# Two stages of a transformer block joined: gated MLP, choice of experts and gated experts in one software pipeline

## The chip, the cores and the metric

The kernel is one program on one core of a Trainium2 chip. The metric is the device time of the program in microseconds. The core has a matrix engine (TensorE, PE in the profile), VectorE (DVE), ScalarE (ACT), GpSimd (POOL) and SyncE (SP), which run in parallel and meet at semaphores.

## The reference, cut to what matters

Two layers of attention, cross attention or a filter, and a feed-forward part, on x of 4096 tokens by 256, all in float32. The change touches the feed-forward part of the first layer alone, which is the sum of a gated MLP and of a choice of 8 of 1024 experts for each of 4 heads:

```python
q = (hidden_states @ Wq).reshape(b, t, 2, H, RET // 2)
sim = jnp.einsum('btphn,hkpn->pbthk', q, keys)
sc, ix = jax.lax.top_k(sim, KPH)
...
scores, pk = jax.lax.top_k(all_sc, KPH)
idx = jnp.take_along_axis(all_ix, pk, axis=-1)
de = down_embed[idx]
ue = up_embed[idx]
w = jnp.einsum('btd,bthkd->bthk', hidden_states, de)
w = jax.nn.silu(w) * jax.nn.softmax(scores, axis=-1)
experts_states = jnp.einsum('bthk,bthkd->btd', w, ue)
mlp = jax.nn.silu(hidden_states @ Wg + bg) * (hidden_states @ Wu + bu) @ Wd + bd
return mlp + experts_states
```

KPH is 8, H is 4, there are 64 keys for each half of an index and 1024 experts, and the MLP has 1024 hidden units. An index is 64 times the first key plus the second, so 16 of the first 64 keys span the experts (NX = 16, NK = 64 in the kernel).

## The kernel before, in words

The tokens lie in 32 tiles (NT) of 128 tokens; four tiles (TPC) are a chunk of 512 columns (CH), of which there are eight (NC). `X` is the activation by tokens, `XT` its transpose. The feed-forward part is two functions, each a block of its own with a barrier of all engines behind it.

`mlp_gates` (L805) has 64 hidden steps, one for each chunk and each 128 hidden units f. A step is two products (`pg`, `pu`, L862), `Silu` of the first on ACT (L918), and product with the other on DVE (L935), which writes `h` in the room of the tile `early`. `pg`, `pu`, `sg` and `psim` have two buffers (DEPTH = 2), so PE may be two steps ahead. Behind every second step stands `similar` (L873), the 512 key scores of one tile; DVE takes the eight best of each of 8 lists (`lists`, L943), adds them in pairs (`pairs`, L951) and takes the eight best sums of each head (`pick`, L959), and ACT keeps the scores in `sim` (L904, L906). Behind every other second step stands `output` (L883), one tile of the MLP's result, a chunk late; DVE adds two of them at a time to `X` (L967). GpSimd adds the bias `bd` to `X` at the stage's start (L845). At its end one `Exp`, one sum and one `Ln` for all 32 tiles make `shift`, the logarithm of each softmax's denominator.

`peer_experts` (L1008) then goes through the 32 tiles. For each of 4 heads DVE forms the 16 x 64 sums of scores (`pair_sums`, L1064), ACT takes `Exp` with `shift` as a bias by rows (L1050), and DVE keeps those at or above the threshold (`gate`, L1076). DVE adds the second head's gates to the first's (L1082) and sets the rest of a row so that it sums to the number of heads (L1089, L1093). The three gate tiles that are left (`SUMS` = 3) are transposed by products with the identity that add up in PSUM (`turn`, L1153). PE projects the tile on all experts (`project`, L1139), ACT takes `Silu` (L1055, with a table load of its own, and one back to `Exp` on L1050), DVE multiplies it with the transposed gates (`weigh`, L1101), PE multiplies that with `up` (`combine`, L1163), and DVE adds the result to `X` (L1106).

The order of the instructions of each engine is written out by hand in loops over the tiles. No planner is at work.

Of the kernel before, what the change touches and what calls it, by code (L numbers as in the profile page):

```python
# [16 lines left out]
P = 128  # L17
B, S, D = 4, 1024, 256
N = B * S
NT = N // P  # L20
# [784 lines left out]
def mlp_gates(nc, weights, landed, LOADS, room, X, XT, sim, thr, shift, next_loads, next_landed):  # L805


    FT = FF // P
    SIM = 2 * NH * NK
    XW = NH * NX  # L810
    with ExitStack() as ctx:
        m = Mem(nc, ctx)
        wg, wu, wd, bg, bu, bd, wq_t, keys = weights
        h = room[:, :, :].rearrange("p k (f c) -> p k f c", f=FT)
        sg = m.sb("sg", [P, DEPTH, CH])
# [3 lines left out]
        picks = m.sb("picks", [P, NT, NH, TOPK])  # L819
        z = m.sb("z_g", [P, NT, NH])  # L820
        logz = m.sb("logz", [P, NT, NH])
        warm = m.sb("warm_m", [P, 1])
        pg = m.ps("pg", [P, DEPTH, CH])
        pu = m.ps("pu", [P, DEPTH, CH])
        po = m.ps("po_m", [P, 2, 2, D])
        psim = m.ps("psim", [P, DEPTH, SIM])
        g_ready, u_ready, sg_ready, h_ready = m.sem("g_ready"), m.sem("u_ready"), m.sem("sg_ready"), m.sem("h_ready_m")
        o_ready, added, biased = m.sem("o_ready_m"), m.sem("added_m"), m.sem("biased_m")
        pw_ready, w_ready = m.sem("pw_ready_g"), m.sem("w_ready_g")
        sim_ready, sim_kept = m.sem("sim_ready"), m.sem("sim_kept")  # L830
        best_ready, sums_ready, picked = m.sem("best_ready"), m.sem("sums_ready"), m.sem("picked")
        tail, exp_ready, log_ready = m.sem("tail_g"), m.sem("exp_ready_g"), m.sem("log_ready_g")
        block = ctx.enter_context(nc.Block())

        @block.sync
        def _(sp):
            for dst, src in next_loads:
                sp.dma_start(dst, src).then_inc(next_landed, 16)
# [9 lines left out]
        def _(pe):  # L848
            def fold_keys():
                for k in range(DT):  # L850
                    for g in range(SIM // P):
                        mm = pe.matmul(psim[:, k, g * P:(g + 1) * P], wq_t[:, g, k * P:(k + 1) * P], keys[:, g, :],
                                       start=True, stop=True)
                mm.then_inc(pw_ready, 1)

            def hidden(c, f):
                n = c * FT + f
                if n >= DEPTH:
                    pe.wait_ge(h_ready, n - DEPTH + 1)
                for w, dst, done in ((wg, pg, g_ready), (wu, pu, u_ready)):  # L860
                    for k in range(DT):
                        mm = pe.matmul(dst[:, f % DEPTH, :], w[:, k, f * P:(f + 1) * P], XT[:, k, c * CH:(c + 1) * CH],  # L862
                                       start=(k == 0), stop=(k == DT - 1))
                    mm.then_inc(done, 1)

            def similar(i):
                if i == 0:
                    pe.wait_ge(w_ready, 1)
                if i >= DEPTH:
                    pe.wait_ge(best_ready, i - DEPTH + 1)  # L870
                    pe.wait_ge(sim_kept, i - DEPTH + 1)
                for k in range(DT):
                    mm = pe.matmul(psim[:, i % DEPTH, :], XT[:, k, i * P:(i + 1) * P], wsim[:, k, :],  # L873
# [3 lines left out]
            def output(c, t):  # L877
                if t == 0:
                    pe.wait_ge(h_ready, (c + 1) * FT)
                if t % 2 == 0 and c:  # L880
                    pe.wait_ge(added, (c - 1) * 2 + t // 2 + 1)
                for f in range(FT):
                    mm = pe.matmul(po[:, t // 2, t % 2, :], h[:, c % DEPTH, f, t * P:(t + 1) * P], wd[:, f, :],  # L883
                                   start=(f == 0), stop=(f == FT - 1))
                if t % 2 == 1:
                    mm.then_inc(o_ready, 1)
# [3 lines left out]
            for c in range(NC):  # L890
                for f in range(FT):
                    hidden(c, f)
                    if f % 2 == 0:
                        similar(c * TPC + f // 2)
                    elif c:
                        output(c - 1, f // 2)
            for t in range(TPC):
                output(NC - 1, t)

        @block.scalar  # L900
        def _(act):
            def keep_similar(i):
                act.wait_ge(best_ready, i + 1)
                act.copy(sim[:, i, 0:XW].rearrange("p (h x) -> p h x", h=NH),  # L904
                         psim[:, i % DEPTH, 0:NH * NK].rearrange("p (h x) -> p h x", h=NH)[:, :, 0:NX])
                act.copy(sim[:, i, XW:], psim[:, i % DEPTH, NH * NK:]).then_inc(sim_kept, 1)  # L906

            act.wait_ge(landed, 16 * LOADS)
            act.wait_ge(pw_ready, 1)
            act.copy(wsim[:, :, :], psim[:, :, :]).then_inc(w_ready, 1)  # L910
            act.activation(warm[:, :], bg[:, 0:1], ACT.Silu)
            for c in range(NC):
                for f in range(FT):
                    n = c * FT + f
                    act.wait_ge(g_ready, n + 1)
                    if n >= DEPTH:
                        act.wait_ge(h_ready, n - DEPTH + 1)
                    act.activation(sg[:, f % DEPTH, :], pg[:, f % DEPTH, :], ACT.Silu, bias=bg[:, f:f + 1]).then_inc(sg_ready, 1)  # L918
                    if f % 2 == 0 and n:
                        keep_similar(c * TPC + f // 2 - 1)  # L920
            keep_similar(NT - 1)
            act.wait_ge(tail, 1)
            act.activation(picks[:, :, :, :], picks[:, :, :, :], ACT.Exp).then_inc(exp_ready, 1)
            act.wait_ge(tail, 2)
            act.activation(logz[:, :, :], z[:, :, :], ACT.Ln).then_inc(log_ready, 1)

        @block.vector
        def _(dve):
            def hidden(c, f):
                n = c * FT + f  # L930
                dve.wait_ge(u_ready, n + 1)
                dve.wait_ge(sg_ready, n + 1)
                if f == 0 and c >= DEPTH:
                    dve.wait_ge(o_ready, (c - DEPTH + 1) * 2)
                dve.scalar_tensor_tensor(h[:, c % DEPTH, f, :], pu[:, f % DEPTH, :], bu[:, f:f + 1], sg[:, f % DEPTH, :],  # L935
                                         ALU.add, ALU.mult).then_inc(h_ready, 1)

            def lists(i):
# [3 lines left out]
                for g in range(2 * NH):  # L942
                    last = dve.max(best[:, i % DEPTH, g, :], psim[:, i % DEPTH, g * NK:(g + 1) * NK])  # L943
# [12 lines left out]
            def pick(i):  # L956
                dve.wait_ge(sums_ready, i + 1)
                for h in range(NH):
                    last = dve.max(picks[:, i, h, :], sums[:, i % DEPTH, h, :])  # L959
                last.then_inc(picked, 1)  # L960

            def add(c, pair):
                j = c * 2 + pair
                dve.wait_ge(o_ready, j + 1)
                dve.wait_ge(biased, j + 1)
                x = X[:, 2 * j:2 * j + 2, :]
                dve.tensor_tensor(x, po[:, pair, :, :], x, ALU.add).then_inc(added, 1)  # L967

            dve.wait_ge(landed, 16 * LOADS)
            for c in range(NC):  # L970
                for f in range(FT):
                    hidden(c, f)
                    if f % 2 == 1:
                        i = c * TPC + f // 2
                        lists(i)
                        if i:
                            pick(i - 1)
                        pairs(i)
                    elif f == 0 and c >= 2:
                        add(c - 2, 1)  # L980
                    elif f == 4 and c:
# [1638 lines left out]
```

## Time and profile before

| | us |
|---|---|
| median of 3 runs (range) | 2714.09 (2709.71 to 2716.16) |
| the profiled execution, its time | 2711.37 |
| its span, first to last instruction | 2709.3 |
| PE busy, share of the span | 2508.7, 93% |
| DVE busy | 1753.1, 65% |
| ACT busy | 1343.2, 50% |
| POOL busy | 333.3, 12% |

The mean granted clock of TensorE is 0.967 of full speed. Busy times are averages over stages with different limits. A timeline row gives the start of a group of equal instructions, the time from the first one's start to the last one's end, the engine, line, operation, tiles and shapes, and how many there are (x). An instruction may begin before the one ahead of it has ended, so the distance of two starts says what one occupies, its duration what a waiting engine sees.

### The profile page before, as it was taken

How to read it: one execution, taken by the hardware profiler on the slowest of the kernel's cores; microseconds unless marked ns; L12 is line 12 of the kernel's file. 1: busy time of each engine (PE TensorE's matmuls, PEld its weight loads, DVE VectorE, ACT ScalarE, POOL GpSimd, SP SyncE). 2: the span in 40 equal slices, each digit the busy share in tenths (PEclk: the TensorE clock that was granted, in tenths of full speed). 3: DMA queues.
4: the chain of work that ended last, by engine and by line, in shares of the span. 5: the costliest groups of instructions: out<-in, count | busy, mean ns of one | idle time of the engine just before them, and what ended most of it. 6: DMA issues, size and time to landing. Idle time of an engine off the chain costs nothing. (4 is left out here: it accounts for less than half of the span.)

```text
span 2709.3 us, 53308 instructions
## 1 busy us (share of the span) xinstructions
PE 2508.7 (93%) x22674; PEld 1582.9 (58%) x22674; DVE 1753.1 (65%) x2931; ACT 1343.2 (50%) x2196; POOL 333.3 (12%) x191
## 2 busy tenths in 40 slices
PE   6999999999998989999999999988979798888887
PEld 4522222222222655555579999977445687878785
DVE  1878888888881654323359999983779344545455
ACT  3477777777777651111136666653222243434343
POOL 4300000000000031000000000000204434242420
PEclk8999999999999989999999999989989699999998
DMA  6542313232201100000000000010011223232320
GB/s 174 146 59 25 48 25 45 28 40 32 25 1 30 49 32 0 1 1 0 1 1 1 1 1 1 1 37 1 0 55 73 91 66 100 77 100 80 96 81 18
DMA packets 84963, 111.19 MB, mean 41 GB/s; under 512 B 19060, under 2 KB 67831, under 8 KB 82167
## 3 DMA queue, kind: packets, MB, share of 16 engines
q1 hardware_dynamic: 84726, 107.79, 16.8%
q8 instruction: 179, 2.93, 0.5%
q14 instruction: 58, 0.47, 0.1%
HBM read 82.19 MB, written 25.17 MB: 40 GB/s over the span
## 5 line engine op out<-in xcount | busy, mean ns | idle before, releaser
L418 DVE TENSOR_REDUCE top<-scores 128x1 f32<-128x1024 f32 x512 | 602.7, 1218 | 120.4 <-PE scores L254 120.2
L401 ACT ACTIVATE XT<-front 128x512 f32<-128x512 f32 x1024 | 552.8, 600 | 155.2 <-PE front L265 142.6
L254 PE MATMUL scores<-ks,qs 96*128 96x512 bf16 x1024 | 342.8, 382 | 17.5 <-DMA ks<-k_parts 12.6
L265 PE MATMUL front<-qs,ks 99*128 99x512 bf16 x1024 | 347.8, 384 | 10.5 <-DMA qs<-top_rows 6.0
L265 PEld LDWEIGHTS front<-qs,ks 99*128 99x128 bf16 x1024 | 97.6, 97 | 326.7 <-ACT XT L401 238.1
L1050 ACT ACTIVATE early<-early,shift 128x1024 f32<-128x1024 f32 x128 | 147.1, 1149 | 142.4 <-DVE early L1064 142.0
L935 DVE SCALAR_TENSOR_TENSOR early<-pu,bu,sg 128x512 f32<-128x512 f32 x64 | 48.0, 751 | 258.9 <-PE pu L862 258.9
L918 ACT ACTIVATE sg<-pg,bg 128x512 f32<-128x512 f32 x64 | 44.0, 687 | 309.1 <-PE pg L862 309.1
L1153 PE MATMUL pgt<-ident,spare 128*128 128x128 f32 x1536 | 186.6, 279 | 6.7 <-DVE spare L1082 5.0
L1153 PEld LDWEIGHTS pgt<-ident,spare 128*128 128x128 f32 x1536 | 180.6, 193 | 14.1 <-DVE spare L1093 7.2
L254 PEld LDWEIGHTS scores<-ks,qs 96*128 96x128 bf16 x1024 | 100.2, 98 | 113.5 <-DMA ks<-k_parts 13.0
L1064 DVE TENSOR_TENSOR early<-sim 128x1024 f32<-128x1024 f32 x128 | 156.3, 1222 | 2.3
L2028 POOL TENSOR_SCALAR xb<-hot_d,own_k 128x1024 f32<-128x1024 f32 x32 | 121.2, 3788 | 151.0 <-DMA hot_d<-kept_xt 149.5
L274 PE MATMUL front<-XT 128*32 128x512 f32 x960 | 127.8, 605 | 0.0
L2094 PE MATMUL ring_s<-ohu,expert_slot 128*64 128x128 f32 x2048 | 119.0, 279 | 9.5 <-ACT XT L2259 3.7
L1280 POOL TENSOR_TENSOR X<-X,Z 128x1024 f32<-128x1024 f32 x8 | 18.5, 2351 | 874.5 <-ACT Z L1535 874.5
L2094 PEld LDWEIGHTS ring_s<-ohu,expert_slot 128*64 128x64 f32 x2048 | 115.9, 141 | 12.2 <-ACT XT L2259 4.4
L1076 DVE SCALAR_TENSOR_TENSOR spare<-early,thr 128x1024 f32<-128x1024 f32 x96 | 122.8, 1279 | 0.1
L782 POOL TENSOR_SCALAR X<-X,rstd_t,shift_t 128x256 f32<-128x256 f32 x32 | 17.3, 554 | 849.2 <-DVE shift_t L688 849.2
L1139 PE MATMUL pw_e<-XT,spare 128*128 128x128 f32 x1024 | 119.6, 275 | 1.6 <-PEq L50 1.6
L862 PE MATMUL pg<-XT,spare 128*128 128x512 f32 x256 | 120.7, 593 | 0.0
L862 PE MATMUL pu<-XT,spare 128*128 128x512 f32 x256 | 120.3, 592 | 0.0
(320 smaller groups left out, 4179.1 us busy)
## 6 DMA issues: line engine op xcount, KB each, us to landing
qs<-q_parts SPq DMA_DIRECT2D x96, 128.0 KB, 5.7
ks<-k_parts SPq DMA_DIRECT2D x96, 128.0 KB, 6.2
expert_slot<-in_b_up SPq DMA_DIRECT2D x4, 2048.0 KB, 8.2
expert_slot<-in_a_up SPq DMA_DIRECT2D x4, 2048.0 KB, 10.5
hot_d<-kept_xt SPq DMA_DIRECT2D x128, 64.0 KB, 2.1
expert_slot<-in_route_down SPq DMA_DIRECT2D x4, 2048.0 KB, 11.4
q_parts<-spare SPq DMA_DIRECT2D x16, 384.0 KB, 2.9
k_parts<-spare SPq DMA_DIRECT2D x16, 384.0 KB, 3.0
```

Of the source, the lines that this page charges most:

```text
L254: mm = pe.matmul(scores[:, slot, half * CH:(half + 1) * CH], qs[0:STACK, u % SLOTS, h, q * P:(q + 1) * P], ks[0:STACK, u % SLOTS, h, half ...
L265: pe.matmul(scores_t[:, n % BANKS, :], ks[0:ROWS, u % SLOTS, h, kb * P:(kb + 1) * P], qs[0:ROWS, u % SLOTS, h, qh * CH:(qh + 1) * CH], sta ...
L274: mm = pe.matmul(acc[h * 32:(h + 1) * 32, :], v_of(u // NG * KB + kb, (u % NG * HG + h) * (HD + 1), 2 * HD), probs[:, t % DEPTH, h, :], st ...
L401: act.activation(probs[:, t % DEPTH, h, :], scores_t[:, n % BANKS, :], ACT.Exp, scale=float(HD) ** -0.5).then_inc(probs_ready, 1)
L418: dve.tensor_reduce(top[:, n % TOPS:n % TOPS + 1], scores[:, slot, :], AX.X, ALU.max).then_inc(job_read, 1)
L862: mm = pe.matmul(dst[:, f % DEPTH, :], w[:, k, f * P:(f + 1) * P], XT[:, k, c * CH:(c + 1) * CH], start=(k == 0), stop=(k == DT - 1))
L1050: act.activation(expd[:, n % DEPTH, :], both[:, n % DEPTH, :], ACT.Exp, bias=shift[:, i, h:h + 1]).then_inc(exp_ready, 1)
L1064: dve.tensor_tensor(both[:, n % DEPTH, :].rearrange("p (x y) -> p x y", x=NX), xk.unsqueeze(2).to_broadcast([P, NX, NK]), yk.unsqueeze(1). ...
L1076: dve.scalar_tensor_tensor(dst, both[:, n % DEPTH, :], thr[:, i, h:h + 1], expd[:, n % DEPTH, :], ALU.is_ge, ALU.mult, accum_out=taken[:, ...
L1153: mm = pe.matmul(pg[:, i % DEPTH, e, :], gates[:, i % DEPTH, part, e * P:(e + 1) * P], ident[:, :], start=(part == 0 and e % 4 == 0), stop ...
L2028: pool.tensor_scalar(xb[:, :, k * W1 + part * 8:k * W1 + part * 8 + 8], xs[:, :, :, :].rearrange("p q t n -> p n (q t)"), own[:, k:k + 1], ...
L2094: mm = pe.matmul(ring[r2 * W2:(r2 + 1) * W2, g % RING, f * P:(f + 1) * P], slots[phase][:, i * PER_BANK + f, :], ohu[:, r2, phase, :], sta ...
```

## The change

`mlp_gates` and `peer_experts` become one function, `feed_forward`, with one loop of 37 iterations on each engine. Iteration i does the MLP's two hidden steps and the choice of experts of tile i, and the experts' part of tile j = i - 4 (LAG = TPC); ACT and DVE prepare the sums and `Exp` of tile k = j + 1 one iteration ahead of its gates.

- `pg`, `pu`, `sg`, `psim`, the transposed gates, `pw`, `act_t`, `both` and `expd` now have one buffer each (the last two one for each head).
- DVE adds all four heads' gates in place (`add_gates` twice, `add_heads`), so that one tile is left to transpose, by `pe.transpose` in place of products that add up.
- The sums of one head (head 3) are made by ACT, in 16 `Identity` operations of 64 columns with a bias by rows (`own_sums`).
- `output` leaves its PSUM sum open and `combine` closes it, so that one addition to `X` for each tile takes the place of two.
- The `Exp` and `Ln` of the denominators run for each pair of tiles (`logs`) instead of once.

The diff, cut to its core (what is not shown sets up tiles and semaphores, or is moved unchanged):

```diff
 PE
+            def hidden(i, half):
+                n = 2 * i + half
...
+                if n:
+                    pe.wait_ge(h_ready, n)
                 for w, dst, done in ((wg, pg, g_ready), (wu, pu, u_ready)):
...
+            def turn(j):
+                pe.wait_ge(gates_ready, j + 1)
+                if j:
+                    pe.wait_ge(weighted_ready, j)
+                for e in range(ET):
+                    mm = pe.transpose(pt[:, e, :], gates[:, e * P:(e + 1) * P], ident[:, :])
+                mm.then_inc(turned, 1)
+
+            def output(j):
+                pe.wait_ge(h_ready, (j // TPC + 1) * FT)
+                if j:
+                    pe.wait_ge(added, j)
...
+            def combine(j):
+                pe.wait_ge(weighted_ready, j + 1)
+                for e in range(ET):
+                    mm = pe.matmul(po[:, 0:D], weighted[:, e, :], up[:, e, :], start=False, stop=(e == ET - 1))
+                mm.then_inc(o_ready, 1)
...
+            for i in range(NT + LAG + 1):
+                j = i - LAG
+                if i < NT:
+                    hidden(i, 0)
+                if j >= 1:
+                    combine(j - 1)
+                if 0 <= j < NT:
+                    project(j)
+                if i < NT:
+                    hidden(i, 1)
+                    similar(i)
+                if 0 <= j < NT:
+                    turn(j)
+                    output(j)
 ACT
+            def own_sums(k):
+                act.wait_ge(sim_kept, k + 1)
+                if k:
+                    act.wait_ge(add_ready, 3 * k - 1)
+                s = k % RING
+                for x in range(NX):
+                    last = act.activation(both[:, OWN, x * NK:(x + 1) * NK], sim[:, s, XW + OWN * NK:XW + (OWN + 1) * NK],
+                                          ACT.Identity, bias=sim[:, s, OWN * NX + x:OWN * NX + x + 1])
+                last.then_inc(own_ready, 1)
+
+            def powers_of(k):
+                act.wait_ge(shift_ready, k // 2 + 1)
+                for n, head in enumerate(ORDER):
...
+                    if k:
+                        act.wait_ge(gate_ready, (k - 1) * NH + n + 1)
+                    act.activation(expd[:, head, :], both[:, head, :], ACT.Exp,
+                                   bias=shift[:, k % KEPT, head:head + 1]).then_inc(exp_ready, 1)
...
+            def logs(pair):
+                act.wait_ge(powers_ready, pair + 1)
+                act.activation(powers[:, :, :], powers[:, :, :], ACT.Exp).then_inc(exp_powers, 1)
+                act.wait_ge(z_ready, pair + 1)
+                act.activation(logz[:, :], z[:, :], ACT.Ln).then_inc(log_ready, 1)
...
+            for i in range(NT + LAG):
+                j, k = i - LAG, i - LAG + 1
+                if i < NT:
+                    hidden(i, 0)
+                if 0 <= k < NT:
+                    own_sums(k)
+                if 0 <= j:
+                    act.wait_ge(w_ready, j + 1)
+                    if j:
+                        act.wait_ge(weighted_ready, j)
+                    act.activation(act_t[:, :, :], pw[:, :, :], ACT.Silu).then_inc(act_ready, 1)
+                if i < NT:
+                    hidden(i, 1)
+                if 0 <= k < NT:
+                    powers_of(k)
+                if i < NT:
+                    keep_similar(i)
+                if i and i % 2 == 0 and i <= NT:
+                    logs(i // 2 - 1)
 DVE
+            def add_gates(j, to, other):
+                dve.wait_ge(gate_ready, j * NH + other + 1)
+                dve.tensor_tensor(both[:, to, :], both[:, to, :], both[:, other, :], ALU.add).then_inc(add_ready, 1)
+
+            def add_heads(j):
...
+                dve.scalar_tensor_tensor(gates[:, :], both[:, 0, :], 1.0, both[:, 2, :], ALU.mult, ALU.add,
+                                         accum_out=taken[:, :]).then_inc(add_ready, 1)
...
+            for i in range(NT + LAG + 1):
+                j, k = i - LAG, i - LAG + 1
+                gating, summing = 0 <= j < NT, 0 <= k < NT
+                odd = i % 2 == 1 and 3 <= i <= NT + 1
+                if gating:
+                    gate(j, 0)
+                if odd:
+                    total(i // 2 - 1)
+                if gating:
+                    gate(j, 1)
+                if odd:
+                    shifts(i // 2 - 1)
+                if i < NT:
+                    hidden(i, 0)
+                if gating:
+                    add_gates(j, 0, 1)
+                    gate(j, 2)
+                if summing:
+                    if k:
+                        dve.wait_ge(add_ready, 3 * k - 2)
+                    dve.wait_ge(sim_kept, k + 1)
+                    pair_sums(k, 1)
+                if j >= 1:
+                    add(j - 1)
+                if gating:
+                    gate(j, 3)
+                    add_gates(j, 2, 3)
+                    add_heads(j)
+                    add_rest(j)
+                if summing:
+                    pair_sums(k, 0)
+                    pair_sums(k, 2)
+                if i < NT:
+                    hidden(i, 1)
+                    lists(i)
+                if 1 <= i <= NT:
+                    pick(i - 1)
+                if i < NT:
+                    pairs(i)
+                if i and i % 2 == 0 and i <= NT:
+                    below_best(i // 2 - 1)
+                if gating:
+                    weigh(j)
```

## Rows read from the trace of the kernel before

**Rows 1.** Windows: MLP stage, expert stage, everything behind; columns in the first line.

```profile
core 0: us, PE busy (x) PEld busy (x) DVE busy (x) ACT busy (x) POOL busy (x), PEclk, DMA share, GB/s
1005.10:1396.00 390.90, 389.25 (x1168) 222.43 (x1169) 126.32 (x501) 62.45 (x136) 19.64 (x16) 0.99 0.02 6
1396.00:1812.50 416.50, 406.97 (x3072) 387.36 (x3072) 402.75 (x513) 262.07 (x225) 0.00 (x0) 0.99 0.00 1
1812.50:2709.30 896.80, 766.43 (x13430) 615.56 (x13430) 497.47 (x994) 315.77 (x525) 243.69 (x97) 0.92 0.21 66
```

**Rows 2.** Timeline, PE in the MLP stage: start us, us, engine, line, op, tiles, count.

```profile
1064.06 3.62 PE L883 MATMUL po_m<-spare,early 128*128 128x256 f32 x16
...
1070.95 1.88 PE L873 MATMUL psim<-wsim,XT 128*128 128x512 f32 x4
...
1072.67 1.88 PE L862 MATMUL pg<-XT,spare 128*128 128x512 f32 x4
...
1076.10 3.62 PE L883 MATMUL po_m<-spare,early 128*128 128x256 f32 x16
```

**Rows 3.** Timeline, one tile of the expert stage, all engines.

```profile
1602.61 3.65 PEld L1139 LDWEIGHTS pw_e<-XT,spare 128*128 128x128 f32 x32
...
1609.03 1.28 ACT L1055 ACT_TABLE_LOAD   x1
1609.54 3.76 PEld L1153 LDWEIGHTS pgt<-ident,spare 128*128 128x128 f32 x32
...
1610.21 1.22 DVE L1064 TENSOR_TENSOR early<-sim 128x1024 f32<-128x1024 f32 x1
1610.33 1.02 ACT L1055 ACTIVATE early<-pw_e 128x1024 f32<-128x1024 f32 x1
1611.36 0.42 DVE L1106 TENSOR_TENSOR X<-po_e,X 128x256 f32<-128x256 f32 x1
1611.37 1.28 ACT L1050 ACT_TABLE_LOAD   x1
1611.69 1.28 DVE L1076 SCALAR_TENSOR_TENSOR spare<-early,thr 128x1024 f32<-128x1024 f32 x1
1612.66 1.15 ACT L1050 ACTIVATE early<-early,shift 128x1024 f32<-128x1024 f32 x1
...
1622.25 3.76 PEld L1153 LDWEIGHTS pgt<-ident,spare 128*128 128x128 f32 x32
```

**Rows 4.** Timeline, start of the MLP stage.

```profile
1005.19 19.64 POOL L845 TENSOR_TENSOR X<-X,bd 128x512 f32<-128x512 f32 x16 [2.67 <-POOLq L50]
...
1008.75 2.25 PE L862 MATMUL pg<-XT,spare 128*128 128x512 f32 x4
...
1019.74 5.38 DVE L951 TENSOR_TENSOR sums<-best 128x256 f32<-128x256 f32 x1
```

**Rows 5.** Timeline, last instruction of the expert stage.

```profile
1811.00 0.42 DVE L1106 TENSOR_TENSOR X<-po_e,X 128x256 f32<-128x256 f32 x1 [3.81 <-PE po_e L1163]
```

**Rows 6.** Timeline, eight transposes of the cross attention.

```profile
969.76 1.04 PE L584 MATMUL pt_t<-ident,X 128*128 128x128 f32 x8
```

**Rows 7.** Timeline, DVE and ACT in the MLP stage.

```profile
1064.27 0.75 DVE L935 SCALAR_TENSOR_TENSOR early<-pu,bu,sg 128x512 f32<-128x512 f32 x1 [4.40 <-PE pu L862]
1064.93 1.14 DVE L943 MAX8 best<-psim 128x8 f32<-128x64 f32 x8
...
1066.49 0.41 DVE L951 TENSOR_TENSOR sums<-best 128x256 f32<-128x256 f32 x1
...
1069.43 0.69 ACT L918 ACTIVATE sg<-pg,bg 128x512 f32<-128x512 f32 x1 [6.20 <-PE pg L862]
...
1070.11 0.39 ACT L906 COPY sim<-psim 128x256 f32<-128x256 f32 x1
```

**Rows 8.** Timeline, four ACT operations with two column operands, and the next.

```profile
1830.61 2.08 ACT L1464 ACTIVATE X<-X,shift_0f,rstd_0f 128x256 f32<-128x256 f32 x4 [0.44 <-DVE shift_0f L1569]
1832.60 0.56 ACT L1471 COPY XT<-pa 128x512 f32<-128x512 f32 x1
```

**Rows 9.** Timeline, tail of the MLP stage: ACT's load between Exp and Ln.

```profile
1383.36 1.28 ACT L925 ACT_TABLE_LOAD   x1
```

More of the change, by code:

```diff
@@ L818, in mlp_gates @@
         sums = m.sb("sums", [P, DEPTH, NH, TOPK * TOPK])
[L819 to L826 removed]
+        sim = m.sb("sim", [P, RING, XW + NH * NK])
+        picks = m.sb("picks", [P, KEPT, NH, TOPK])
@@ L874, in similar, with project @@
                                    start=(k == 0), stop=(k == DT - 1))
                 mm.then_inc(sim_ready, 1)
[L877 to L881, printed above, removed]
-                for f in range(FT):
[L883 to L886, printed above, removed]
+            def project(j):
+                if j == 0:
+                    pe.wait_ge(e_landed, 16 * len(e_loads))
+                else:
+                    pe.wait_ge(act_ready, j)
+                for e in range(ET):
+                    for k in range(DT):
+                        mm = pe.matmul(pw[:, e, :], down[:, k, e * P:(e + 1) * P], XT[:, k, j * P:(j + 1) * P],
+                                       start=(k == 0), stop=(k == DT - 1))
+                mm.then_inc(w_ready, 1)
@@ L888, in _ @@
+            def combine(j):
+                pe.wait_ge(weighted_ready, j + 1)
+                for e in range(ET):
+                    mm = pe.matmul(po[:, 0:D], weighted[:, e, :], up[:, e, :], start=False, stop=(e == ET - 1))
+                mm.then_inc(o_ready, 1)
             pe.wait_ge(landed, 16 * LOADS)
             fold_keys()
[L890 to L896, printed above, removed]
@@ L908, in _ @@
             act.wait_ge(landed, 16 * LOADS)
-            act.wait_ge(pw_ready, 1)
-            act.copy(wsim[:, :, :], psim[:, :, :]).then_inc(w_ready, 1)
+            act.wait_ge(fold_ready, 1)
+            act.copy(wsim[:, :, :], fold[:, :, :]).then_inc(fold_kept, 1)
             act.activation(warm[:, :], bg[:, 0:1], ACT.Silu)
[L912 to L920, printed above, removed]
@@ L957, in pick @@
                 dve.wait_ge(sums_ready, i + 1)
-                for h in range(NH):
-                    last = dve.max(picks[:, i, h, :], sums[:, i % DEPTH, h, :])
+                for head in range(NH):
+                    last = dve.max(picks[:, i % KEPT, head, :], sums[:, i % DEPTH, head, :])
                 last.then_inc(picked, 1)
[L962 to L981, printed above, removed]
-                        add(c - 1, 0)
```

339 lines of the change are left out of this document (129 added, 210 removed).

## The prediction, as put on record before the changed kernel ran

> **What bounds the kernel now.** I read the windows first, to see what each of the two stages costs and which engine fills it, then one tile of each stage in the timeline. In the windows [rows 1] the MLP stage has PE busy 389 of 391 us and DVE and ACT far from it; the expert stage has PE busy 407 and DVE 403 of 416.5. The granted clock is 0.99 in both, so 2.4 GHz nearly throughout. What stands behind, 897 us, the change doesn't touch.
>
> In the MLP stage one tile takes 1076.10 - 1064.06 = 12.04 us of PE [rows 2]: two hidden steps of 3.43 (1072.67 to 1076.10), `similar` 1.72 (1070.95 to 1072.67), and so 3.46 for `output`. DVE and ACT wait for it. In the expert stage the same instruction comes back after 1622.25 - 1609.54 = 12.71 us [rows 3]. There PE has `project` and `combine`, 6.93 (1602.61 to 1609.54), and the rest, 5.78, for 24 products with the identity. DVE starts its next instruction as soon as the last is over, so DVE is the bound by a little. The sum is 24.75 us a tile, 792 for 32 tiles; from 1005.19 [rows 4] to the last addition's end, 1811.42 [rows 5], it is 806.2, so 14 are filling and draining.
>
> **PE after the change.** It keeps 12.04 + 6.93. The 5.78 of products with the identity go, and eight transposes come: eight of them take (1.04 - 0.27)/7 x 8 = 0.88 [rows 6], where 0.27 is an estimate of one's duration that moves the sum by under 0.1. PE: 19.85 us a tile, about 20.1 with the hand-offs at `combine` and at the hidden step. That alone would save 32 x 4.7 = 150 us if nothing else were in the way.
>
> **DVE after the change.** By distance of starts, a 1024-column sum takes 1.15 (1610.21 to 1611.36), a small addition 0.33, a gate at most 1.28, `weigh` the same as a sum [rows 3]; a hidden step's product 0.66, and lists with picks 1.56, pairs 0.41 [rows 7]. Per tile: three `pair_sums` instead of four 3.45, four gates 5.1, `add_gates` twice 2.4, `add_heads` with its accumulator 1.3, the rest of the row 0.25 (estimate), `weigh` 1.2, addition 0.33, two hidden products 1.35, lists, picks and pairs 2.0, small operations of the pair 0.25. That is 17.6, below PE. DVE is not the bound by its busy time.
>
> **ACT after the change.** Two `Silu` of 512 columns at 0.69 [rows 7]; `Silu` of `pw` 1.02; four `Exp` of 1.15 each from start to end [rows 3], 4.3 in all if they overlap by 0.09 as the ACT operations of [rows 8] do (0.585 long by 2.08 - 3 x 0.497, 0.497 apart), 4.6 if not; the copies of `sim` 0.5, from 0.39 for 256 columns [rows 7] and an estimated 0.1 ahead. Table loads of 1.28: one to `Exp`, one back to `Silu`, as now [rows 3], and one to `Ln` for each pair of tiles. That the last is needed is shown by the load between `Exp` and `Ln` [rows 9].
>
> The 16 `Identity` of 64 columns are not in this trace. Nearest is the ACT operation of 256 columns with two column operands, 0.497 apart [rows 8]. From above 0.33: its 0.497 less 192 columns at 0.86 ns, the slope from 0.39 for 256 columns [rows 7] to the 1.15 for 1024 of an `Exp` [rows 3] less an operand's 0.1. From below 0.13, by taking both operands away at 0.1 each (a `Silu` of 512 with one takes 0.69, and 0.39 + 256 x 0.86 ns is 0.61, so 0.08 to 0.1). They have one operand: 0.23, so 16 x 0.23 and the end of the last, 3.8 us. I take this value because the nearest row has the same operation and differs by one operand and its columns. Ends: 2.2 and 5.4.
>
> **The ring that sets the time.** With one buffer for each head, ACT and DVE take turns. Start with `own_sums` at time 0; it needs the second `add_gates` of the tile before. ACT: `own_sums` 3.8, `Silu` of `pw` 1.02, `Silu` of the second hidden step 0.69, load 1.28, `Exp` 4.3, copies 0.5, load 1.28, `Silu` of the next first hidden step 0.69, hand-offs 0.1: 13.7. DVE then can't go on before this last `Silu`: hidden product 0.67, `add_gates` 1.15, gate 1.28, `pair_sums` 1.15, addition 0.33, gate 1.32 with its hand-off, `add_gates` 1.26: 7.1, and the next `own_sums` starts. That makes 20.8 us. What DVE has besides (the rest of its adding 1.5, two `pair_sums` 2.3, hidden product, lists, pairs, `weigh` until 9.4, two gates until 12.0) lies beside ACT's 13.7, with 1.7 to spare; if the cover went, those two gates would cost 2.5. After an even i, `logs` puts the small `Exp`, a load and `Ln` into ACT's part, 0.1 + 1.28 + 0.2 = 1.6; DVE's `total` waits for that `Exp` with both gates behind it, which still end ahead of the `Silu`. So 22.4 in every second iteration.
>
> What is queued behind the added waits: behind ACT's wait ahead of `own_sums` stand both `Silu`, all `Exp` and the copies, and DVE's next gates and its hidden product wait for those; behind DVE's wait for the first `Silu` stands its whole chain. PE is ahead of this ring: `turn` waits for `gates_ready` at 1.5, `output` ends at 5.9, the hidden step waits for `h_ready` at 6.2, `combine` for `weigh` at 9.4, `project` ends at 16.6, hidden step and `similar` at 21.8, and the next `turn` is due at 22.3. PE has 0.5 to 2 us to spare.
>
> **The sum.** Start: the first product comes at 1008.75 [rows 4]. With one buffer a hidden step in the first three iterations costs 3.43 and a wait of 1.1 for `Silu`'s and DVE's ends; iteration 9.7, and 10.2 and 12.1 for the first two, since the product's start is slow and DVE's `pairs` is held until 1025.1 as now [rows 4] (it ends with GpSimd's 19.64 us; the old buffers hide this). So iteration 3 starts at 1040.7. Then nothing overlaps: `lists` ends at 1042.0, copies 0.5, three loads 3.9, `Exp`, `Ln` and `Silu` 1.1: 1047.5; `own_sums`, `Silu`, load, `Exp`, copies, load and `Silu` 12.6: 1060.1; DVE's 7.1: 1067.2. From there 27 turns of the ring to i = 31, 14 of 22.4 and 13 of 20.8: 584. Behind it the hidden steps are gone and DVE's own chain is longer than ACT's: 18.1 for the first (9.4 until `weigh` is over, then all of the gating at the prices above), 19.7 for the next, where `total` and `shifts` hold the second gate until `Exp` and `Ln` with their loads are over, 17.5 without these, 16.3 without a `pair_sums`, and 8.0 for the last `weigh`, `combine` (3.4) and addition: 79.6. End: 1067.2 + 584 + 79.6 = 1730.8, against 1811.4. That saves 80.6 us. The loads of the experts' weights are issued first thing, as now, and are wanted only at i = 4, some 50 us later; SP and GpSimd have nothing else queued. One barrier less is in the noise. The profiled execution's own time is 2711.4, so 2630.8; the median of the runs is 2.7 higher, so **2633**.
>
> **Two rules weighed.** The load to `Ln` stands in a row [rows 9]. The Trainium skill (ScalarE: Activation LUTs, Table sets: the hidden batching unit) names a set that holds both `exp` and `ln`. By that the load would go, and the sum would be 14 x 1.28 = 18 us lower; here the trace disagrees, the set in use had to be changed.
>
> The other is on a switch of tables. ACT is busy with a load for 1.28 and `Silu` starts 1.30 after the load did; `Exp` starts 1.29 after the next load [rows 3]. The Trainium skill (ScalarE: Activation LUTs, What ACT_TABLE_LOAD costs) adds a drain of 1.38 to each load, 2.66 for a switch. By that rule five switches for two tiles would cost 2.5 x 1.38 x 28 = 97 us more, and the kernel would be slower, near 2730.
>
> **The rivals.**
> - PE takes over as the bound. If the `Identity` cost 0.13 each, the ring is 19.2 and 20.8, and PE's 20.1 decides in the plain iterations: 553 instead of 584, near **2602**. For it: the small copy-like operations on ACT overlap well. Against: a column operand has a price.
> - ACT dearer: `Identity` at 0.33 and `Exp` at 4.6 make the ring 1.9 longer: 27 x 1.9 = 51, near **2684**. A clock at 0.92, as in the last window [rows 1], gives PE 21.7 and adds less than that.
> - The cover fails: `Exp` of the first head comes too late, or a wait I took as met isn't, and two gates move into the ring: 27 x 2.5 = 68, near **2701**.
> - Slower: ACT's small operations don't shrink with their columns. At the 0.497 of [rows 8] each, `own_sums` takes 8.0 instead of 3.8: 28 x 4.2 = 118, near **2751**. It decides from 80.6/28 = 2.9 us a tile more, 0.42 each. Against it: ACT needs 0.39 for 256 columns and 0.69 for 512, so columns are paid for.
> - Slower: a switch costs twice its load: 2.5 x 1.28 x 28 = 90 us, near **2723**. Against it: the starts 1.30 and 1.29 behind the loads [rows 3].
> - The change doesn't do what it says, and the stages take turns instead of overlapping: a period at or over 24.75, no gain. PE's chain above speaks against it.
>
> **How the numbers follow.** Forecast 0.50 (its own range 2615 to 2655), PE the bound 0.12, ACT dearer 0.22, the cover fails 0.06, both slower ones 0.07 together, no gain 0.03. A measurement of this kernel can tell about 0.2% from no change, 5.4 us. Faster: 0.90; same 0.03; slower 0.07. The range reaches from the PE-bound case to the failed cover: 2598 to 2702.
>
> **What would show it.** In the profile after: the time between two `own_sums` of one tile and the next alternates near 20.8 and 22.4; the 16 `Identity` take 3.8 us; ACT stands idle once per iteration, ahead of them, waiting for DVE's `add_gates`, and never for PE; DVE waits for ACT's `Silu` of the first hidden step; PE waits at `turn` or at `combine`; eight transposes take 0.9; no load is longer than 1.3. It is wrong if ACT waits for PE, if DVE has no idle time, if PE runs without gaps, or if the period is over 24.75.

## The result, and the profile after

| | before | after |
|---|---|---|
| median (range) | 2713.18 us (2709.71 to 2716.16, 4 runs) | 2624.02 us (2620.90 to 2625.82, 4 runs) |
| the profiled execution, its time and span | 2711.37, 2709.3 | 2625.82, 2623.9 |

The ratio is 0.9673, with a 95% interval of 0.9658 to 0.9687: the change makes the kernel 89 us faster. 2633 was forecast, in a range of 2598 to 2702.

The page's first part, of the changed kernel:

```profile
PE 2376.2 (91%) x21394; PEld 1437.5 (55%) x21394; DVE 1777.0 (68%) x2894; ACT 1477.1 (56%) x2753; POOL 333.4 (13%) x191
```

PE is busy 132 us less, DVE 24 more and ACT 134 more. The windows over the joined stage (its filling, the full loop, the four last tiles) and over everything behind; they answer to [rows 1]:

```profile
core 0: us, PE busy (x) PEld busy (x) DVE busy (x) ACT busy (x) POOL busy (x), PEclk, DMA share, GB/s
1005.10:1066.00 60.90, 50.50 (x138) 25.20 (x138) 25.89 (x68) 26.41 (x49) 19.63 (x16) 0.88 0.11 35
1066.00:1630.00 564.00, 536.48 (x2422) 371.28 (x2422) 452.85 (x802) 370.54 (x756) 0.00 (x0) 1.00 0.00 1
1630.00:1727.00 97.00, 74.62 (x384) 61.80 (x383) 73.79 (x108) 62.10 (x115) 0.00 (x0) 0.91 0.00 1
1727.00:2623.90 896.90, 767.01 (x13456) 620.37 (x13454) 497.81 (x995) 315.97 (x525) 243.73 (x97) 0.93 0.21 66
```

The full loop has TensorE granted at 1.00 and busy 536 of 564 us. PE was filled before as well [rows 1], 24.75 us a tile in the two stages together; now it has 19.85 us of work a tile, by the prediction's terms, and 5% of gaps.

One turn of the ring on ACT, from the timeline, in an iteration with `logs`. It starts with the 16 small `Identity` (L980), then come `Silu` of `pw`, `Silu` of the hidden step, and the loads around `Exp` and `Ln`:

```profile
1412.62 3.93 ACT L980 ACTIVATE both<-sim 128x64 f32<-128x64 f32 x16 [7.18 <-DVE both L1110]
1416.46 1.00 ACT L1025 ACTIVATE act_t<-pw_e 128x1024 f32<-128x1024 f32 x1
1417.37 0.67 ACT L972 ACTIVATE sg<-pg,bg 128x512 f32<-128x512 f32 x1
1418.05 1.28 ACT L993 ACT_TABLE_LOAD   x1
1419.35 4.27 ACT L993 ACTIVATE expd<-both,shift 128x1024 f32<-128x1024 f32 x4
...
1424.15 1.28 ACT L1009 ACT_TABLE_LOAD   x1
...
1425.67 1.28 ACT L972 ACT_TABLE_LOAD   x1
1426.97 0.69 ACT L972 ACTIVATE sg<-pg,bg 128x512 f32<-128x512 f32 x1
1434.85 3.93 ACT L980 ACTIVATE both<-sim 128x64 f32<-128x64 f32 x16 [7.20 <-DVE both L1110]
```

The same on DVE: `total` waits 0.93 for the small `Exp`, the hidden product waits 1.90 for `Silu`, and the second `add_gates` (L1110) ends when the next `Identity` start:

```profile
1424.16 0.22 DVE L1087 TENSOR_REDUCE z_g<-powers 128x8 f32<-128x64 f32 x1 [0.93 <-ACT powers L1007]
...
1427.76 0.75 DVE L1044 SCALAR_TENSOR_TENSOR early<-pu,bu,sg 128x512 f32<-128x512 f32 x1 [1.90 <-ACT sg L972]
...
1433.53 1.22 DVE L1110 TENSOR_TENSOR both<-both 128x1024 f32<-128x1024 f32 x1
```

And on PE, the transposes (L928) of two tiles, `output` (L937) and the hidden step between:

```profile
1414.13 1.08 PE L928 MATMUL pgt<-ident,gates 128*128 128x128 f32 x8
1415.04 3.62 PE L937 MATMUL po_m<-spare,early 128*128 128x256 f32 x16
...
1418.94 1.98 PE L897 MATMUL pg<-XT,spare 128*128 128x512 f32 x4 [0.28 <-DVE early L1044]
...
1436.33 1.09 PE L928 MATMUL pgt<-ident,gates 128*128 128x128 f32 x8 [1.51 <-DVE gates L1122]
```

From 1412.62 to 1434.85 is 22.23 us; the turn before it, without `logs`, began at 1392.10 and takes 20.52. ACT has one long pause in a turn, and DVE short ones in which it waits for `Silu`. PE's waits are short: 1.51 at the transposes in every second tile, and about 0.3 at the hidden step in every tile. Who waited for whom, summed over 1100 to 1600 us (us, times, longest):

```profile
ACT both L980 <- DVE both L1110: 165.4, 23, 7.2
DVE early L1044 <- ACT sg L972: 75.6, 41, 2.2
PE pg L897 <- DVE early L1044: 6.9, 23, 0.6
```

ACT's 7.2 us in each of 23 turns is DVE's part of the ring. ACT waits for PE nowhere in these turns.

The last instructions of the stage answer to [rows 5]:

```profile
1722.74 1.97 PE L928 MATMUL pgt<-ident,gates 128*128 128x128 f32 x8 [3.14 <-DVE gates L1122]
...
1724.50 4.45 PE L937 MATMUL po_m<-spare,early 128*128 128x256 f32 x16
...
1728.78 3.62 PE L944 MATMUL po_m<-up,weighted 128*128 128x256 f32 x16
1732.44 0.42 DVE L1134 TENSOR_TENSOR X<-po_m,X 128x256 f32<-128x256 f32 x1 [6.47 <-PE po_m L944]
```

### The profile page after: what moved, and what is told of

Its sections match the earlier page's. It is cut to its first block and busy times, and to the rows that moved or that the text cites. A ratio compares the mean times of both kernels' runs of the same rounds, so it can differ in the third digit from the quotient of the medians.

```text
span 2623.9 us, 51315 instructions
## 1 busy us (share of the span) xinstructions
PE 2376.2 (91%) x21394; PEld 1437.5 (55%) x21394; DVE 1777.0 (68%) x2894; ACT 1477.1 (56%) x2753; POOL 333.4 (13%) x191
## 5 line engine op out<-in xcount | busy, mean ns | idle before, releaser
L980 ACT ACTIVATE both<-sim 128x64 f32<-128x64 f32 x512 | 125.8, 334 | 220.6 <-DVE both L1110 220.6
L1105 DVE SCALAR_TENSOR_TENSOR both<-both,picks,expd 128x1024 f32<-128x1024 f32 x128 | 162.5, 1281 | 3.5 <-ACT expd L993 3.5
L897 PE MATMUL pg<-XT,spare 128*128 128x512 f32 x256 | 126.3, 616 | 16.9 <-DVE early L1044 16.9
L993 ACT ACTIVATE expd<-both,shift 128x1024 f32<-128x1024 f32 x128 | 136.5, 1137 | 0.4
L944 PE MATMUL po_m<-up,weighted 128*128 128x256 f32 x512 | 117.8, 384 | 5.2 <-DVE weighted L1129 5.2
L919 PEld LDWEIGHTS pw_e<-XT,spare 128*128 128x128 f32 x1024 | 119.4, 192 | 2.1 <-issue 0.5
L937 PE MATMUL po_m<-spare,early 128*128 128x256 f32 x512 | 118.1, 384 | 0.0
```

The source lines that it names most:

```text
L897: mm = pe.matmul(dst[:, :], w[:, k, f * P:(f + 1) * P], XT[:, k, c * CH:(c + 1) * CH], start=(k == 0), stop=(k == DT - 1))
L919: mm = pe.matmul(pw[:, e, :], down[:, k, e * P:(e + 1) * P], XT[:, k, j * P:(j + 1) * P], start=(k == 0), stop=(k == DT - 1))
L980: last = act.activation(both[:, OWN, x * NK:(x + 1) * NK], sim[:, s, XW + OWN * NK:XW + (OWN + 1) * NK], ACT.Identity, bias=sim[:, s, OWN ...
L993: act.activation(expd[:, head, :], both[:, head, :], ACT.Exp, bias=shift[:, k % KEPT, head:head + 1]).then_inc(exp_ready, 1)
L1105: dve.scalar_tensor_tensor(both[:, head, :], both[:, head, :], picks[:, j % KEPT, head, TOPK - 1:TOPK], expd[:, head, :], ALU.is_ge, ALU.m ...
```

## The experiments

**1. A term of the ring made longer.** The same sums in 32 operations of 32 columns.

```diff
-for x in range(NX):
-    last = act.activation(both[:, OWN, x * NK:(x + 1) * NK], sim[:, s, XW + OWN * NK:XW + (OWN + 1) * NK],
+for n in range(2 * NX):
+    x, at = n // 2, n % 2 * NK // 2
+    last = act.activation(both[:, OWN, n * NK // 2:(n + 1) * NK // 2],
+                          sim[:, s, XW + OWN * NK + at:XW + OWN * NK + at + NK // 2],
```

> ScalarE makes the sums of head 3 in 32 operations of 32 columns instead of 16 of 64: the same sums, 16 fixed costs more. From the changed kernel's own rows (3.93 us for 16, so 0.24 each, of which some 0.05 are columns) the 32 take 32 x 0.21 = 6.9 us, 2.9 more. Theory 1, the ring of ScalarE and VectorE sets the period: each of the 28 full iterations gets 2.9 us longer (20.54 and 22.22 become 23.4 and 25.1), the whole 2624 + 28 x 2.9 = 2705 us. Theory 2, TensorE sets the period and ScalarE's 7.2 us of idle time are room: no change up to that room, 2624 us.

Measured 2720.98 us (2717.83 to 2723.78), 1.0035 of before (1.0019 to 1.0051). ACT's timeline, three starts in a row:

```profile
1387.52 6.89 ACT L981 ACTIVATE both<-sim 128x32 f32<-128x32 f32 x32 [7.20 <-DVE both L1112]
...
1411.04 6.89 ACT L981 ACTIVATE both<-sim 128x32 f32<-128x32 f32 x32 [7.20 <-DVE both L1112]
...
1436.23 6.89 ACT L981 ACTIVATE both<-sim 128x32 f32<-128x32 f32 x32 [7.20 <-DVE both L1112]
```

The 32 take 6.89 us, 2.96 more than 3.93, and the turns are 23.52 and 25.19, 2.98 and 2.97 more than 20.54 and 22.22. All of it comes out in the period. The whole is 97 us longer (92 by the profiled executions), not 81: I counted 28 full iterations, but every one of the 32 tiles has its sums, and 32 x 2.97 is 95. Three microseconds more in the ring undo the whole gain.

**2. TensorE relieved.** Half of the projection's sum is left out.

```diff
-for k in range(DT):
+for k in range(1):
     mm = pe.matmul(pw[:, e, :], down[:, k, e * P:(e + 1) * P], XT[:, k, j * P:(j + 1) * P],
```

> TensorE leaves out the second of the two products over the hidden width in the projection on the experts (half of its sum), 1.8 us of PE in each tile; nothing of the other engines changes. Theory 1 (ring): the period stays 20.54 and 22.22, PE waits longer for the gates at the transposes; the four last tiles hardly change; 2624 us within 4. Theory 2 (TensorE bound): 28 x 1.8 = 50 us less, 2574 us.

Measured 2627.12 us (2625.89 to 2628.36), 0.9692 of before (0.9672 to 0.9712). The starts of `own_sums` stay 20.54 and 22.22 apart, and PE's wait ahead of the transposes grows from 16.3 us in 11 waits to 38.6 in 23, from 1100 to 1600 us. 1.8 us less of PE in each tile buys nothing, so PE, at 95% the busiest engine, is not the bound.

**3. One table load out of the ring.** `Ln` is left out, a copy stands in its place.

```diff
-act.activation(logz[:, :], z[:, :], ACT.Ln)
+act.copy(logz[:, :], z[:, :])
```

> The logarithm of the denominators is left out (a copy stands in its place, in whatever table is loaded), so one of the five table loads of two tiles goes. Theory 1 (ring): the period after an even iteration falls from 22.22 by the load's 1.28 to 20.9; 14 to 16 of these: 2624 - 19 = 2605 us. If a switch also costs a drain, as the page on ScalarE has it, the period falls by up to 2.6 and the time by 40. Theory 2 (TensorE bound): no change, 2624 us.

Measured 2609.15 us (2608.46 to 2609.84), 0.9625 of before (0.9606 to 0.9645), 15 less. The turn with `logs` takes 21.19, 1.03 less. ACT's timeline shows why it isn't 1.28:

```profile
1410.44 0.25 ACT L1007 ACTIVATE powers<-powers 128x64 f32<-128x64 f32 x1
1410.98 0.20 ACT L1009 COPY logz<-z_g 128x8 f32<-128x8 f32 x1 [0.29 <-DVE z_g L1087]
1411.20 1.28 ACT L972 ACT_TABLE_LOAD   x1
```

The load used to hide DVE's `total`; without it ACT waits 0.29 for that. 16 x 1.03 = 16.5 is near the 15. The run also bears on the rule weighed in the prediction: the Trainium skill (ScalarE: Activation LUTs, What ACT_TABLE_LOAD costs) has 2.66 us for a switch. Here the trace disagrees: the load takes 1.28, it starts 0.02 after the copy ahead of it has ended, and in the timeline above `Silu` starts at 1426.97, 1.30 after its load did. No drain is seen on either side, and a switch less is worth 1.03 in a turn.

**4. `own_sums` out of the ring.** A second buffer for head 3, in the room of `wq_t`, which nobody reads after `fold_keys`.

```diff
+own = (both[:, OWN, :], wq_t[:, :, :].rearrange("p g d -> p (g d)"))
...
-if k:
-    act.wait_ge(add_ready, 3 * k - 1)
+if k >= DEPTH:
+    act.wait_ge(add_ready, 3 * (k - 1) - 1)
...
-last = act.activation(both[:, OWN, x * NK:(x + 1) * NK],
+last = act.activation(own[k % DEPTH][:, x * NK:(x + 1) * NK],
...
-dve.tensor_tensor(both[:, to, :], both[:, to, :], both[:, other, :], ALU.add).then_inc(add_ready, 1)
+more = own[j % DEPTH] if other == OWN else both[:, other, :]
+dve.tensor_tensor(both[:, to, :], both[:, to, :], more, ALU.add).then_inc(add_ready, 1)
...
```

What is not shown lets `Exp` and `gate` of head 3 use the same two buffers.

> Head 3's sums get a second buffer (in the room of the folded query weights, which are done with), so ScalarE need not wait for the second addition of gates before it makes the next tile's. Theory 1 (ring): the 3.9 us of sums leave the ring and fall into ScalarE's idle 7.2 us; TensorE becomes the bound at its 19.85 us of work a tile and a hand-off or two, period 20.0 in both kinds of iteration: 27 x (21.38 - 20.0) = 37 us less, 2587 us. Theory 2 (TensorE already the bound): no change. A rival within theory 1: another wait closes a ring at once, and the period stays over 20.5, near 2605 us.

Measured 2570.76 us (2566.39 to 2574.41), 0.9485 of before (0.9465 to 0.9505), 53 us below the changed kernel. The window and the waits of the full loop:

```profile
core 0: us, PE busy (x) PEld busy (x) DVE busy (x) ACT busy (x) POOL busy (x), PEclk, DMA share, GB/s
1100.00:1600.00 500.00, 500.00 (x2316) 358.54 (x2316) 427.17 (x766) 356.76 (x714) 0.00 (x0) 1.00 0.00 1
```

```profile
ACT act_t L1027 <- PE pw_e L920: 104.2, 25, 4.2
DVE early L1046 <- PE pu L898: 52.1, 25, 2.3
```

PE has no gap left, and ACT and DVE now wait for PE. The turn is 19.94 us on average (20.08 and 19.80). That is 27 x 1.44 = 39 us, as expected. Another 15 or so come in the last iterations, which I hadn't counted: from ACT's `Silu` of the last tile's first hidden step to the stage's end it takes 76 us instead of 92, as `own_sums` no longer waits for `add_gates` there either. The two make up the 53 us by luck: in the profiled executions the stage is 63 us shorter (1005.80 to 1668.09), as the filling is some 8 shorter too, and what stands behind the stage takes 8 us more.

**5. The sums of head 3 on VectorE.** ACT's 16 operations go, DVE gets one.

```diff
-if 0 <= k < NT:
-    own_sums(k)
...
 pair_sums(k, 0)
 pair_sums(k, 2)
+pair_sums(k, OWN)
```

> VectorE makes head 3's sums in one more sum of 1024 columns (1.15 us) behind the other two; ScalarE's 16 small operations (3.93 us) are gone. Theory 1 (ring): ScalarE's part falls from 13.4 to 9.5 us, the ring from 20.54 and 22.22 to 17.8 and 19.5 with the extra sum beside it, and TensorE is the bound at the 19.9 to 20.1 a tile that the run with sums made ahead showed; in the four last iterations VectorE is the bound and pays 1.15 each. Near that run's 2571 us plus 5, 2576 us. Theory 2 (VectorE's busy time counts): 32 x 1.15 = 37 us more than the changed kernel, 2661 us.

Measured 2573.40 us (2567.84 to 2575.29), 0.9487 of before (0.9467 to 0.9507). Giving the work back to the engine with more busy time is 51 us faster than the changed kernel: where the operation stands in the ring counts, not whose busy share it adds to. On DVE they stand in the stretch in which ACT works, and ACT no longer makes them between the second `add_gates` and its `Exp`.

**6. Is TensorE the bound of experiment 4?** Its kernel with the edit of experiment 2.

> The version with head 3's sums made ahead, and the second half of the projection's sum left out, 1.8 us of TensorE a tile. If TensorE is the bound of that version (busy 500 of 500 us in the middle), the period falls from 19.94 until the next ring closes: ScalarE's own work of 13.7 and 15.2 us is far below, VectorE's is 17.6 and its wait for the first hidden step's product stays; 18.3 to 18.6 us, 27 x 1.5 = 40 us less than 2571, 2531 us. If not, 2571 us.

Measured 2520.29 us (2519.36 to 2521.22), 0.9294 of before (0.9275 to 0.9312), 50 below experiment 4. The same 1.8 us of PE that were worth nothing in the ring come out in full in every turn here: turns of 17.10 and 19.21, 18.15 on average instead of 19.94, 48 us in 27 turns. I had expected the next ring to close at 18.3 to 18.6; it lies lower, as PE is still busy 460 of 460 us (1100 to 1560). That the whole is 50 less is luck in part: in the profiled executions the stage is 42 us shorter, as the last iterations gain nothing, and what stands behind it 8.5.

**7. One part of the change alone.** The kernel before, in its two stages, with all heads' gates added by VectorE and one tile transposed.

```diff
+dve.tensor_tensor(gates[:, s, 1, :], gates[:, s, 1, :], gates[:, s, 2, :], ALU.add)
+dve.scalar_tensor_tensor(gates[:, s, 0, :], gates[:, s, 0, :], 1.0, gates[:, s, 1, :], ALU.mult, ALU.add,
+                         accum_out=taken[:, s, 0:1]).then_inc(total_ready, 1)
...
-turn(i, 0)
-turn(i, 1)
-turn(i, 2)
+turn(i)
```

> The kernel before, two stages, with one part of the change alone: VectorE adds all heads' gates and TensorE transposes one tile. VectorE gets two additions (2.5 us with their waits) and loses three reads of the accumulator and one small operation (0.5), so its tile goes from 12.71 to 14.7 us; TensorE falls to 7.8 us of 14.7. Theory 1 (the addition pays only under the joined loop's cover): 32 x 2.0 = 64 us slower than the kernel before, 2777 us, and more if TensorE's clock is granted at half in its gaps. Theory 2 (fewer products on TensorE are the gain in themselves): up to 32 x 4.9 us less.

Measured 2783.91 us (2782.19 to 2785.30), 1.0265 of before (1.0248 to 1.0283). Three rows of the timeline, the additions to `X` of two tiles and a projection between, and the window of the expert stage:

```profile
1602.11 0.42 DVE L1109 TENSOR_TENSOR X<-po_e,X 128x256 f32<-128x256 f32 x1 [0.27 <-PE po_e L1159]
...
1607.81 5.06 PE L1142 MATMUL pw_e<-XT,spare 128*128 128x128 f32 x32
...
1617.07 0.42 DVE L1109 TENSOR_TENSOR X<-po_e,X 128x256 f32<-128x256 f32 x1
```

```profile
1396.00:1880.00 484.00, 318.59 (x1774) 294.38 (x1772) 473.39 (x479) 261.52 (x225) 0.00 (x0) 0.83 0.00 1
```

The tile takes 14.96 us instead of 12.71, 2.25 more: 32 x 2.25 = 72, against 71 measured. DVE, busy 473 of 484 us, sets it. PE is busy 319 of 484 us, its granted clock falls to 0.83, and a projection takes 5.06 us where 32 such products take 3.73 in the joined loop. So adding on VectorE costs 71 us in the two stages. From here to the changed kernel it is 71 + 89 = 160 us, which belong to the joined loop and to all else in the change, the sums on ScalarE among it. The counterpart, the joined loop with three tiles transposed as before, was not run. By the prediction's terms PE would have up to 24.75 us of work a tile in it, as before, so that it could hardly gain. This is an estimate; by it the change needs both parts.

**8. A little more of TensorE.** The changed kernel with `turn` by products with the identity.

```diff
-mm = pe.transpose(pt[:, e, :], gates[:, e * P:(e + 1) * P], ident[:, :])
+mm = pe.matmul(pt[:, e, :], gates[:, e * P:(e + 1) * P], ident[:, :], start=True, stop=True)
```

> The changed kernel with the transposes made by products with the identity again (one tile of them): TensorE's work goes from 19.85 to 20.75 us a tile, ring untouched. Theory 1 (ring, TensorE with 0.5 to 2 us to spare, measured waits 1.5 and 0.3 us per two tiles at the transposes and 0.6 at the hidden step): the period of two tiles, 42.77, holds 41.5 of TensorE's work and about 0.6 of hand-offs, so the time grows by 0 to 5 us, 2624 to 2629 us. Theory 2 (TensorE bound): 32 x 0.9 = 29 us, 2653 us.

Measured 2628.36 us (2627.20 to 2630.00), 0.9691 of before (0.9675 to 0.9707), against 0.9673 of the changed kernel. The intervals overlap, and 29 us more are excluded: the transposes occupy PE 1.8 us instead of 0.9, and the period stays. PE's wait ahead of the transposes from 1100 to 1600 us, first in this kernel, then in the changed one:

```profile
PE pgt L928 <- DVE gates L1122: 8.8, 11, 0.8
```

```profile
PE pgt L928 <- DVE gates L1122: 16.3, 11, 1.5
```

PE's longer work comes out of its own waiting, there and at the hidden step: it is busy 491 of 500 us instead of 477.

**9. GpSimd's additions spread.** Experiment 4's kernel; each of GpSimd's 16 operations waits for every second tile's key scores.

```diff
 for j in range(NT // 2):
+    pool.wait_ge(sim_ready, 2 * j + 1)
```

> The version with head 3's sums made ahead, and GpSimd's 16 additions of the bias spread over the loop, one behind every second tile's key scores, instead of all in the stage's first 20 us. Theory A (VectorE's small sum of two SBUF operands is held until GpSimd's work is over, 5.38 us in the kernel before, 3.9 and 4.9 in two of the runs where GpSimd was still busy): the hold goes, the first three iterations are up to 4 us shorter, and each GpSimd operation of 1.2 us, now under the loop, falls into VectorE's 2.3 us of idle time a tile: 2567 to 2571 us. Theory B: the same 20 us of contention come back inside the loop, where VectorE's chain from the hidden product to the gates is what TensorE's transposes wait for: up to 16 x 1.2 = 19 us more, 2590 us.

Measured 2566.86 us (2562.83 to 2576.00), 0.9458 of before (0.9442 to 0.9474); experiment 4 has 0.9465 to 0.9505, so the two are not told apart by time. What the edit does is in the timeline. DVE in the changed kernel, the lists and the small sum of two SBUF operands behind them; the sum in experiment 4; and the lists and the sum in this kernel:

```profile
1021.88 1.15 DVE L1052 MAX8 best<-psim 128x8 f32<-128x64 f32 x8 [0.96 <-PE psim L908]
1023.06 4.33 DVE L1060 TENSOR_TENSOR sums<-best 128x256 f32<-128x256 f32 x1
```

```profile
1021.00 1.05 DVE L1062 TENSOR_TENSOR sums<-best 128x256 f32<-128x256 f32 x1
```

```profile
1024.01 1.15 DVE L1055 MAX8 best<-psim 128x8 f32<-128x64 f32 x8 [0.96 <-PE psim L910]
1025.20 0.48 DVE L1063 TENSOR_TENSOR sums<-best 128x256 f32<-128x256 f32 x1
```

The sum takes 0.48, and 4.33 in the changed kernel, where it ends 0.3 us behind GpSimd's last addition. The lists, which read PSUM, take 1.15 in both. The Trainium skill (GPSIMD Engine Reference, Specifications) says that GpSimd's SBUF interfaces are shared with VectorE's instructions that have two SBUF inputs; the trace agrees in that only this sum is held. But experiment 4, from which this kernel differs by the edit alone, had no such hold to remove: its sum takes 1.05, though GpSimd works on until 1025.62. In the profiles the sum is held until GpSimd's end in the kernel before, the changed kernel and experiments 5, 7 and 8 (3.88 to 5.38 us), and takes 0.68 to 1.48 in experiments 1, 2, 3, 4 and 6 beside the same work of GpSimd. What decides between the two no run shows, and the 4 us of the expectation were not there to be gained from experiment 4. Inside the loop the turns stay 20.08 and 19.80. GpSimd's additions stand there beside the lists, which read PSUM; only the third met `add_rest`, a DVE operation of one column with two SBUF inputs, at 1071.60, and it took 1.09 instead of 0.22 and ended with GpSimd's. By its median this is the fastest version that computes everything, 146 us below the kernel before.

## Why the prediction was right, point by point

- **What bounds the kernel now** held: the stages' own spans were the lever, and the stage went from 806.2 us to 725.4 (from GpSimd's first operation at 1007.47 to 1732.86), 80.8 less where 80.6 was predicted. Such agreement is luck in part, as three terms were off and cancel: the start by 1.0, the turns by -5.8, the end by 4.6.
- **PE after the change**: eight transposes occupy it for 0.91 (1414.13 to 1415.04), the term was 0.88; from start to end they take 1.08. PE has the time to spare that was put down for it, 0.5 to 2 us, 1.5 on average; in experiments 2 and 8 neither 1.8 us less nor 0.9 us more in a tile moved the median by more than 5 us.
- **ACT, and the `Identity` that no row showed**: 3.93 us for 16, predicted 3.8 between 2.2 and 5.4. They start 0.24 apart and take 0.333 each. The four `Exp` overlap as the operations of [rows 8] do: 4.27 in all.
- **The ring**: the order of the turn is as predicted, 20.54 and 22.22 against 20.8 and 22.4. Experiment 1 shows that its ACT part goes one to one into the period, experiment 4 that it opens when `own_sums` is taken out. 27 turns took 578.2 us (1070.51 to 1648.69), not 584: 5.8 less. ACT's part of a plain turn is 13.3 instead of 13.7: `Silu` of `pw` occupies ACT for 0.91 and not 1.02, the four `Exp` 4.17 and not 4.3, and the 0.1 of hand-offs isn't there. DVE's part is 7.2 instead of 7.1. The two gates end ahead of the `Silu`, as DVE waits 1.90 for it in the turn shown, so the cover held.
- **The start**: `own_sums` of the fifth iteration began 63.0 us after the stage did, predicted 62.0. DVE's `pairs` was held as predicted, which is luck in part, as it wasn't in experiments 1, 2, 3, 4 and 6. One piece was missed: PE had waited 4.3 us for the first logarithm, and its next products of a hidden step took 3.78 and 3.20 instead of 1.88.
- **The end** was mis-sized: 84.2 us instead of 79.6. The first three iterations were 18.14, 20.13 and 17.72 against 18.1, 19.7 and 17.5. In the last term, 16.3 + 8.0 for the last iteration, the step that failed is "8.0 for the last `weigh`, `combine` (3.4) and addition": `output` of the last tile stands on PE between the transposes and `combine`, takes 4.45 there, and the transposes 1.97 instead of 1.08; the granted clock is 0.72 from 1722.7 to 1728.7, behind a pause of PE of 3.14 us. It is 28.2 instead of 24.3. The reason given for the first three was wrong as well, though their sizes came out: DVE's own chain isn't longer than ACT's there, the ring is still closed. In the iteration of 17.72 DVE waits for the first `Exp`, which stands behind `own_sums`, two loads and `Silu`, and ACT waits for the second `add_gates`:

```profile
1695.72 2.48 DVE L1105 SCALAR_TENSOR_TENSOR both<-both,picks,expd 128x1024 f32<-128x1024 f32 x2 [1.18 <-ACT expd L993]
...
1704.68 3.93 ACT L980 ACTIVATE both<-sim 128x64 f32<-128x64 f32 x16 [5.86 <-DVE both L1110]
```

  With DVE alone as the bound, `own_sums` made ahead would have gained nothing there; experiment 4 gained 15 us in the last iterations.
- **Not foreseen**: everything behind the stage took 889.7 us, before 896.6, with the same instructions. The profiles give no sign that the change is the cause: in the nine experiments this part takes between 889.2 and 897.7, and experiments 4 and 6, which differ in the projection alone, are at the two ends. So of the 85.4 us between the two spans 81 are the stage's, and about 5 net come from outside it. That is half of the 9 us between forecast and median; the other half is that the profiled execution was 1.8 us slower than the changed kernel's median, where the forecast put the median 2.2 us above it.
- **The rivals**: PE as the bound is refuted for the changed kernel by experiment 2 and is true of the version of experiment 4, at 19.94 a turn, near the 20.1 that I gave it. "ACT dearer" and the two slower ones are out by the rows of the `Identity` (0.24, not 0.33 or 0.497) and of the loads (1.30 from start to start, not 2.56). The stages do overlap. The other rule weighed, a set with both `exp` and `ln`, stays without effect here: each pair of tiles has its load between the two.

## What to carry to other kernels

When two stages are joined with single buffers, lay one turn on each engine and look for the chain that comes back to its own start. As long as it is longer than the busiest engine's work, its length is the period. A small term in that chain is worth its time in every turn, and a second buffer for one tile, found in the room of a tile that is done with, took 3.9 us out of it (1.4 us a turn were gained until TensorE's own work became the period), while 1.8 us less of the 95% busy engine bought nothing until the ring was open. Count a loop's last iterations with the instructions that stand between, too: they follow another order than the full ones, and terms in the ring are paid there as well.

## What the runs showed of the hardware that I had not expected

- A pause of TensorE can cost nearly as much again. In the changed kernel's timeline four products of 512 columns after a pause of 4.3 us took 3.78 us, the next four 3.20, and those behind them 1.88 again; the granted clock from 1050.9 to 1057.5 is 0.53, near the lower of its two levels, 1.2 of 2.4 GHz. The pauses of 1.51 in the full loop cost nothing more, the granted clock stays 1.00:

```profile
1050.92 3.78 PE L897 MATMUL pg<-XT,spare 128*128 128x512 f32 x4 [4.27 <-DVE early L1044]
1054.50 3.20 PE L897 MATMUL pu<-XT,spare 128*128 128x512 f32 x4
1057.54 1.88 PE L908 MATMUL psim<-wsim,XT 128*128 128x512 f32 x4
```

  In experiment 7, with PE busy 319 of 484 us, the granted clock was 0.83, between the two levels over that stretch, and the projection took 5.06 us.
- ACT's small operations with a column operand are nearly all fixed cost: 16 of 64 columns take 3.93 us, 32 of 32 take 6.89, and they start 0.24 and 0.21 apart. The Trainium skill (ScalarE: Activation LUTs, What ACT_TABLE_LOAD costs) gives 280 ns and 0.833 ns a column for one of them, overlapping by 93: 0.333 alone and 0.24 in a row for 64 columns, and the trace agrees with both.
- The part of the program behind the stage, the same in all eleven kernels, takes 889.2 to 897.7 us in their profiled executions. A difference of two profiles is read best from the stretch that was changed.
